# A two-pass quantised gate/up stage: statistics two steps ahead, ScalarE's weight half moved forward, the inv_gate product on VectorE

## What was changed

The statistics and `h_bf16` of a tile are taken in the step four tiles ahead of it instead of three (`x2_ahead`), with tile 3's in step 0. `DVE_SMOOTHS` goes from 2 to 16: the product with inv_gate is VectorE's for all 16 first-pass jobs, put right ahead of the row maximum; GpSimd keeps the statistics' scalars and the second pass's products. On ScalarE `w_hi` moves from the end of a step to a place ahead of the rounding. The gate/up granules are split in steps 7 to 14, the down granules in steps 22 to 29 without a gap, with their magnitudes taken in steps 19 and 21. The code of `load_x2` and its place in SyncE's list are as before.

```diff
--- before.py
+++ after.py
@@ -85,7 +85,7 @@
         qi8 = at("qi_i8", 204, [P, I], i8)
         junk_early = at("abs_junk_early", 190, [P, 4 * CW], u8)
         junk_late = at("abs_junk_late", 176, [P, 4 * CW], u8)
-        junk_down = [at("abs_junk_down0", unit_kb(16), [P, 4 * CW], u8), at("abs_junk_down1", unit_kb(3), [P, 4 * CW], u8)]
+        junk_down = at("abs_junk_down", unit_kb(16), [P, 4 * CW], u8)
 
         swd_b = at("down_scales_b", c0, [P, NCH, CW], fp32)
         qiT = [at(f"qiT{s}", (c0 + 8 if s < 4 else c1 - 8) + 2 * s, [P, KI, P], fp16) for s in range(8)]
@@ -185,20 +185,19 @@
             return max([p + 1 for p in range(max(0, e - 8), e) if bank(p) == bank(e)], default=0)
 
 
-        DVE_ROUNDS, DVE_SMOOTHS = 3, 2
+        DVE_ROUNDS, DVE_SMOOTHS = 3, NT
 
 
         def x2_ahead(n):
-            return n + 3 if n + 3 < NT else None
+            return n + 4 if n + 4 < NT else None
 
 
         abs_at = {1: ((2, 0), (2, 1)), 2: ((2, 2), (2, 3)), 4: ((3, 0), (3, 1)), 5: ((3, 2), (3, 3)),
-                  19: ((4, 0), (4, 1), (5, 0), (5, 1)), 24: ((6, 0), (6, 1), (7, 0), (7, 1))}
-        scale_at = {6: 2, 20: 3, 25: 4}
-        split_at = {6 + g: (2, g) for g in range(4)}
-        split_at.update({10 + g: (3, g) for g in range(4)})
-        split_at.update({20 + g: (4 + g // 2, g % 2) for g in range(4)})
-        split_at.update({25 + g: (6 + g // 2, g % 2) for g in range(4)})
+                  19: ((4, 0), (4, 1), (5, 0), (5, 1)), 21: ((6, 0), (6, 1), (7, 0), (7, 1))}
+        scale_at = {6: 2, 20: 3, 22: 4}
+        split_at = {7 + g: (2, g) for g in range(4)}
+        split_at.update({11 + g: (3, g) for g in range(4)})
+        split_at.update({22 + g: (4 + g // 2, g % 2) for g in range(8)})
         group_of = (0, 1, 2, 2, 3, 3, 4, 4)
         group_granules = ((0, 4), (4, 8), (8, 16), (16, 20), (20, 24))
 
@@ -512,11 +511,9 @@
                     act.wait_ge(pe_done, tile_end[15])
                 elif n == 16:
                     act.wait_ge(lo_done, 32)
-                elif n == 20:
-                    act.wait_ge(lo_done, 40)
                 if n:
                     act.wait_ge(abs_done, n)
-                junk = junk_early if n < 8 else junk_late if n < 16 else junk_down[n // 20]
+                junk = junk_early if n < 8 else junk_late if n < 16 else junk_down
                 nc.scalar.activation(junk[:, :], raw[:, raw_unit(p, g), :], ACT.Abs,
                                      accum_out=wsum[:, n:n + 1]).then_inc(abs_done, 1)
 
@@ -525,6 +522,8 @@
                 act.wait_ge(wsc_ready, s + 1)
                 if n == 0:
                     act.wait_ge(x2_stored[4], 16)
+                elif n == 32:
+                    act.wait_ge(abs_done, 24)
                 hi = wsl[:, u, 0, :, :].rearrange("p a b -> p (a b)")
                 for a in range(2):
                     if n:
@@ -608,12 +607,14 @@
                     h_bf16(1)
             cast_q(1)
             h_bf16(2)
+            silu(0, 0)
+            h_bf16(3)
             for n in range(JOBS):
                 t = n - NT
                 if 1 <= n <= NT:
                     silu(n - 1, 1)
-                if n == 0:
-                    silu(0, 0)
+                if n in split_at:
+                    w_hi(*split_at[n])
                 if t >= 1:
                     cast_qi(t - 1)
                 if n + 2 < JOBS:
@@ -626,8 +627,6 @@
                     h_bf16(x2_ahead(n))
                 for p, g in abs_at.get(n, ()):
                     w_abs(p, g)
-                if n in split_at:
-                    w_hi(*split_at[n])
             cast_qi(NT - 1)
 
         @block.gpsimd
@@ -712,9 +711,9 @@
                     adjust(n)
             for n in adjust_at[G1]:
                 adjust(n)
+            for n in range(2, NT):
+                ln2_scalars(n)
             for n in range(DVE_SMOOTHS, JOBS):
-                if n < NT:
-                    ln2_scalars(n)
                 smooth(n)
 
         @block.vector
@@ -988,6 +987,9 @@
                     quant_inter(t - 1)
                 if n == 0:
                     evac(0, 0)
+                    ln2_stats(3)
+                if n + 2 < DVE_SMOOTHS:
+                    smooth(n + 2)
                 if n + 2 < JOBS:
                     quantise(n + 2)
                 if n:
```

## The computation

```python
def _dynamic_quant(x, inv_smooth):
    xs = x.astype(jnp.float32) * inv_smooth
    scale = jnp.maximum(jnp.max(jnp.abs(xs), axis=-1, keepdims=True) / QMAX, 1e-08)
    q = jnp.clip(jnp.round(xs / scale), -QMAX, QMAX)
    return (q, scale)

def _quant_gemm(q, x_scale, w_q, w_scale):
    acc = q @ w_q.T
    return acc * x_scale * w_scale[None, :]

def _L0_ffn_ref(x, ...):                     # x: 2048 rows of 2048
    x_flat = x.reshape(-1, H).astype(jnp.bfloat16)
    qg, sg = _dynamic_quant(x_flat, inv_gate)
    qu, su = _dynamic_quant(x_flat, inv_up)
    gate_out = _quant_gemm(qg, sg, w_gate, s_wgate)   # 2048 -> 1024
    up_out = _quant_gemm(qu, su, w_up, s_wup)
    inter = jax.nn.silu(gate_out) * up_out
    inter = jnp.clip(inter, -SWIGLU_LIMIT, SWIGLU_LIMIT).astype(jnp.bfloat16)
    qi, si = _dynamic_quant(inter, inv_inter)
    return _quant_gemm(qi, si, w_down, s_wdown)       # 1024 -> 2048

x = x + _L0_xattn_ref(_layernorm(x), ctx_4096, ...)   # fake-quantised (2, 1024, 2048) @ (2, 2048, 2048)
x = x + _L0_ffn_ref(_layernorm(x), ...)
```

## The kernel as it stood

| | |
|---|---|
| median of 3 executions | 1022.84 us (1021.14 to 1026.75) |
| profiled execution, its own time | 1022.12 us |
| span of its trace | 1020.2 us |
| mean granted TensorE clock | 0.976 of full speed |

### Its profile

One profiled execution on the slowest core, in us unless ns is written; L12 is line 12 of the kernel. 1 busy time (PEld: TensorE's weight loads), 2 busy tenths in 40 slices (PEclk: granted clock), 3 DMA queues, 4 the chain that ended last, 5 costly groups with the idle time before them and its releaser, 6 DMA issues.

```text
span 1020.2 us, 11521 instructions
## 1 busy us (share of the span) xinstructions
PE 936.4 (92%) x4316; PEld 421.1 (41%) x4316; DVE 640.8 (63%) x922; ACT 410.7 (40%) x306; POOL 280.9 (28%) x253
## 2 busy tenths in 40 slices
PE   1799999999987799989889999989789999999998
PEld 0343444444433344434334444434334444444443
DVE  5776376357794553675757689789879544444444
ACT  3756277284523657646465245537352000000000
POOL 1329365444364233323234321313110000000000
PEclk9999999999999899999998999999899999999999
DMA  8797877949759997645445786334336975563222
GB/s 353 274 403 179 302 291 264 372 128 332 276 180 281 334 278 225 197 133 170 140 117 163 225 289 197 105 113 114 108 88 157 322 260 159 174 186 134 83 83 82
DMA packets 139031, 211.00 MB, mean 207 GB/s; under 512 B 104544, under 2 KB 104544, under 8 KB 121824
## 3 DMA queue, kind: packets, MB, share of 16 engines
q1 hardware_dynamic: 127312, 159.40, 50.0%
q10 hardware_dynamic: 11664, 50.86, 13.5%
HBM read 130.55 MB, written 54.53 MB: 181 GB/s over the span
## 4 chain that ended last, share of the span: by engine, by line
PE 39%; DVE 28%; ACT 12%; issue 10%; POOL 6%; DMA 4%; ACTq 1%; DVEq 0%; POOLq 0%
PE ps L1089 22%; PE ps L1077 10%; DVE w_slots L835 7%; PE ps L1057 6%; DVE small_operands L848 6%; DMA ctx_stage<-in_ctx 4%; DVE small_operands L768 3%; ACT q_i L550 3%; ACT w_slots L532 2%; ACT h_bf L542 2%; POOL x_and_xs_even L679 2%; DVE inter L883 2%; PE ps L1026 2%; ACT q_f L559 2%; DVE gate_or_up L875 1%
## 5 line engine op out<-in xcount | busy, mean ns | idle before, releaser
L1077 PE MATMUL ps<-w_slots,qT_even 128*128 128x512 f16 x1024 | 232.6, 389 | 32.7 <-issue 25.7
L1077 PE MATMUL ps<-w_slots,qT_odd 128*128 128x512 f16 x1024 | 228.2, 384 | 13.1 <-issue 6.9
L1057 PE MATMUL ps<-ctx_slot,q1T 128*128 128x512 f16 x1024 | 228.3, 384 | 9.0 <-DVE q1T L748 6.5
L1089 PE MATMUL ps<-w_slots,qiT 128*128 128x512 f16 x1024 | 221.2, 379 | 0.0
L1077 PEld LDWEIGHTS ps<-w_slots,qT_even 128*128 128x128 f16 x1024 | 101.8, 100 | 162.3 <-issue 39.2
L1077 PEld LDWEIGHTS ps<-w_slots,qT_odd 128*128 128x128 f16 x1024 | 100.6, 99 | 139.3 <-issue 15.8
L1057 PEld LDWEIGHTS ps<-ctx_slot,q1T 128*128 128x128 f16 x1024 | 100.6, 99 | 131.1 <-DVE q1T L748 7.2
L1089 PEld LDWEIGHTS ps<-w_slots,qiT 128*128 128x128 f16 x1024 | 100.2, 98 | 120.8
L835 DVE SCALAR_TENSOR_TENSOR w_slots<-w_raw,small_operands,w_slots 128x1024 f16<-128x1024 f32 x48 | 89.1, 1856 | 68.0 <-ACT w_slots L532 65.5
L908 DVE SCALAR_TENSOR_TENSOR down_tmp<-ps,small_operands,down_scales_b 128x512 f32<-128x512 f32 x64 | 48.1, 751 | 118.7 <-PE ps L1089 118.7
L686 POOL TENSOR_TENSOR x_tile<-x_tile,col_bias 128x512 f32<-128x512 f32 x64 | 89.1, 1417 | 33.4 <-DVE x_tile L794 29.7
(11 more groups left out here) (95 smaller groups left out, 711.5 us busy)
## 6 DMA issues: line engine op xcount, KB each, us to landing
ctx_stage<-in_ctx ACTq DMA_DIRECT2D x32, 1024.0 KB, 7.7
w_raw<-in_w_gu SPq DMA_DIRECT2D x16, 1024.0 KB, 10.5
x_tile<-x_scratch SPq DMA_DIRECT2D x16, 1024.0 KB, 7.4
x_tile<-in_x SPq DMA_DIRECT2D x15, 1024.0 KB, 9.6
out_x<-x_tile SPq DMA_DIRECT2D x15, 1024.0 KB, 5.0
x_scratch<-x_tile SPq DMA_DIRECT2D x12, 1024.0 KB, 7.9
x_and_xs_even<-x_scratch SPq DMA_DIRECT2D x8, 1024.0 KB, 5.3
x_and_xs_odd<-x_scratch SPq DMA_DIRECT2D x8, 1024.0 KB, 6.3
```

Of the source, the lines that this page charges most:

```text
L1057: last = nc.tensor.matmul(ps[:, bank(g), :], q1T[m][:, k, :], ctx_s[j % 4][:, k, :], start=(k == 0), stop=(k == KT - 1))
L1077: last = nc.tensor.matmul(ps[:, bank(S2 + i), :], qT[n % 2][:, k, :], wsl[:, unit(p, k // 4), hl, k % 4, :], start=(k == 0 and hl == 0), s ...
L1089: last = nc.tensor.matmul(ps[:, bank(S3 + i), :], qiT[t % 8][:, k, :], wsl[:, unit(4 + c, k // 4), hl, k % 4, :], start=(k == 0 and hl == ...
```

## Forecast, written ahead of the run

The first pass was taken to be bound by a loop of VectorE's work, rounding and the x2 load, the second by TensorE with some idle time. 1023 + 64 - 16 = 1071 us, range 1040 to 1092.

## On the chip

The kernel now needs 4.7% more time.

The changed kernel takes 1070.97 us (1068.12 to 1074.09, 4 runs) against 1022.81 us (4 runs) before: ratio 1.0466, 95% interval 1.0418 to 1.0513. The profiled execution took 1073.33 us, with a span of 1071.6 us and a mean granted TensorE clock of 0.956 against 0.976.

A forecast was written before the change was run, and what follows sets the result against it.

The forecast's parts named there:

- a loop through the load: First pass: load of tile n+4 awaits job n+2's rounding; VectorE stands still through rounding 2.0 us and load 5.3 us.
- The loss in the first pass: First pass, steps 0 to 10: together +66 us, less 2 at the pass's end where TensorE paces again, so 64.
- three plain steps: First-pass steps without weight work: 18.3 us each instead of 14.06, the three costing 13 us more.
- four with magnitude passes: First-pass steps with magnitude passes ahead of the rounding: 22 to 23 us each, the four costing 29 us more.
- four with a granule of w_hi and w_lo: First-pass steps with w_hi ahead of rounding and w_lo behind statistics: 22 to 23 us each, four costing 24 us more.
- The branch of the loop: First-pass plain step: product, row maximum to rounding, rounding, load, statistics, evacuation make 16.8 us; ScalarE adds 1.5, so 18.3.
- The gain behind the first pass: Second pass: most of TensorE's 15.7 us idle in 160 us, put down to granule steps, given back, 16 us.
- The other side: Loads land before VectorE needs them; first pass at TensorE's pace, both passes lose idle time: about 998 us; faster 0.05.

## Review

### Why the prediction was right

The forecast was 1071 us and slower with 0.92; 1070.97 us was measured. Direction and cause were right. That the centre is met to a fraction of a microsecond is luck: the first pass was priced 5 us too high and the gain behind it 7 us too high, which nearly cancel, and inside the first pass larger errors cancel too.

**The main cause: a loop through the load.** The prediction said that with statistics four tiles ahead, the load they need starts only when the rounding of the same step has freed one of the two buffers, so that VectorE, working through its list in order, stands still. It does: its waits for x2 loads are 123 us in the changed kernel, and 0.8 us with the lead put back to three tiles and all else kept, which runs in 994.5 us. Two other changes say the same. With a third buffer and the lead of four tiles the kernel takes 997.2 us. With twelve of the loads cut to half their columns, together 17.1 us shorter, it takes 1051.3 us, 18 to 20 us less. And the deeper lead put alone into the kernel before makes it 68 us slower.

**The loss in the first pass: forecast 64 us, measured 58.6.** The forecast summed eleven steps (0 to 10), each a turn of the chain from one job's row maximum to the next, and came to 66 us before it took off 2. In the two traces these eleven turns lost 46.0 us:

| | forecast | measured |
|---|---|---|
| three plain steps | 13 | 2.9 |
| four with magnitude passes | 29 | 27.4 |
| four with a granule of w_hi and w_lo | 24 | 15.6 |

Plain steps took 15.4 to 16.8 us, where 18.3 was forecast, and the same three had taken 14.5 to 15.6 us before the change, where the forecast reckoned with 14.06. Magnitude steps took 20.7 to 21.1 and once 24.0 us, where the scale of the weights is worked out as well; 22 was forecast. Granule steps took 21.0, where 23 was forecast. One reason is the product, priced at 3.35 us from a row in which GpSimd was at work beside it: it took 2.28. What the sum had left out made up most of the rest: 6.0 us between the start of job 0 and its first step, where the statistics of tile 3, now placed in front of job 2's product, wait 8.3 us for their load; 3.9 us in a fifth granule step; and 2.7 us from there to the start of job 15. Together with the 46.0 that is 58.6.

**The branch of the loop.** The sum went through the product and the row maximum to the rounding, with ScalarE as an addition of 1.5 us. In the trace the statistics release GpSimd's scalars, these release h_bf16 (ScalarE's bf16 copy of the tile), and behind it in ScalarE's list stand the magnitude passes, the silu and then the rounding. With the magnitude passes (4.1 us a step) moved ahead of h_bf16, where ScalarE only waits for the load, their steps fell to 16.6 us and the kernel to 1055.1 us.

**The gain behind the first pass: forecast 16 us, measured 9.4.** The forecast took it all for idle time of TensorE. Only 5.6 us of the 9.4 are; the other 3.8 are matmuls that ran faster, most of them job 15's. The idle time was put down to the steps with a weight granule, and ScalarE's half of it (w_hi) ahead of the rounding was to take nearly all of it away. But VectorE's half (w_lo) then ran beside GpSimd's product, and its pair took 6.3 us instead of 2.7; a granule step stayed at 16.1 us against TensorE's 13.8. With the lead of three tiles, moving the second pass's products to VectorE as well cut TensorE's idle time from 640 to 800 us from 9.3 to 0.9 us.

**The other side: forecast about 998 us if the loads had a lead.** That condition could be made, and the runs with it took 994.5 us (lead of three tiles) and 997.2 us (third buffer).

**What each part of the change is worth.** The deeper lead alone makes the kernel before slower, to 1089.6 us. w_hi ahead of the rounding, together with the new places of the granules and magnitudes, makes it faster, to 995.9 us. VectorE's product in the first pass alone leaves it at 1018.9 us, ratio 0.9972 (0.9945 to 1.0000). TensorE stands idle for 11 to 14 us ahead of job 2 in all three. With the lead of three tiles the transposing DMA that job 2 needs lands 14.9 and 16.6 us after its issue, against a median of 4.9; with the deeper lead it takes 5.3 us, but job 2's row maximum is itself 12 us later. Why that DMA takes so long stays open.

### What to carry to other kernels

When an instruction is moved earlier in an in-order list, look for what has to happen first, and whether that stands behind it in the same step; a deeper lead needs a buffer more, or the wait for the buffer becomes a loop over several engines. Try the parts of a compound change one at a time: here one part gained 24 us, one next to nothing and one lost 68 us, and the part that won was hidden by the one that lost. An idle engine isn't a free one: work on GpSimd that holds up VectorE for as long as VectorE would need for it gains nothing, and can cost.

### What the runs showed of the hardware

VectorE's and GpSimd's tensor operations held each other up. The pair of w_lo (each reads two tensors in on-chip memory) took 2.62 to 2.67 us alone, 5.0 us beside the last part of GpSimd's 4.1 us product in the first pass and 6.31 us in the second, where the product grew to 4.67 us. It went the other way too: GpSimd's operation on 128x1 at L662 took 0.19 us beside a row maximum and 0.69 us at the end of a w_lo pair (both in the changed kernel with GpSimd's products put back), and 1.86 us beside VectorE's product of 2.28 us, ending 0.06 us after it. The Trainium skill's page "SBUF — State Buffer", section "SBUF: two separate sides", says that a VectorE operation with two inputs in on-chip memory and a GpSimd operation that reads on-chip memory share a pair of ports under an exclusive lock, so that the later one is blocked entirely. The traces agree nearly: strictly in turn, pair and product would take 2.67 + 4.10 = 6.8 us, and the pair was through after 6.31. The row maximum, with one input, stayed at 2.28 us beside GpSimd's scalars.

The same product of 128x2048 took 4.10 us on GpSimd and 2.28 us on VectorE when undisturbed, 3.35 us beside GpSimd's adjustments. The Trainium skill's page "Perfetto Trace Analysis", section "Optimizing Scalar/DVE Operations", warns that moving work between these two engines might not help. In the second pass here moving it to VectorE did, from 994.5 to 986.0 us, each on its own chip, with ratios to the kernel before of 0.9751 (0.9708 to 0.9794) and 0.9657 (0.9639 to 0.9675); in the first pass, with nothing else changed, it made no clear difference (0.9972).

In the steps that waited for them from 346 us on, x2 loads of 1024 KB landed 4.9 to 5.3 us after their issue, those of 512 KB after 3.5 to 3.8 us: half the bytes saved less than a third of the time. That is no rule for all loads: those of h_again, also 512 KB, had a median of 5.0 us in the changed kernel.
